# Separate running maxima for even and odd key blocks in an attention kernel, merged once a tile

**Profile.** One profiled execution on the slowest core, in us unless ns is written; L12 is line 12 of the kernel. 1 busy time (PEld: TensorE's weight loads), 2 busy tenths in 40 slices (PEclk: granted clock), 3 DMA queues, 4 the chain that ended last, 5 costly groups with the idle time before them and its releaser, 6 DMA issues. The chain is left out here.

```text
span 2654.4 us, 45760 instructions
## 1 busy us (share of the span) xinstructions
PE 2564.0 (97%) x16296; PEld 1689.2 (64%) x16296; DVE 1872.5 (71%) x2687; ACT 1312.5 (49%) x2427; POOL 1924.1 (72%) x1097
## 2 busy tenths in 40 slices
PE   4999989999999999999999999999999999999597
PEld 3888756666666666666666666666666666665385
DVE  5356457877877777777777777777777777870367
ACT  2344445555555555555555555555555555555213
POOL 1022358888877898888888988898888898888204
PEclk9999989999999999999999999999999999999798
DMA  5374655555566655555776555556765555555543
GB/s 189 92 224 165 231 138 107 119 116 116 115 141 168 152 120 113 117 121 117 148 172 155 118 118 117 112 123 145 170 151 117 116 123 117 116 112 108 172 143 127
DMA packets 192059, 361.10 MB, mean 136 GB/s; under 512 B 50402, under 2 KB 71584, under 8 KB 191840
## 3 DMA queue, kind: packets, MB, share of 16 engines
q0 software_dynamic: 55296, 201.35, 37.2%
q1 hardware_dynamic: 136544, 156.90, 18.2%
HBM read 97.48 MB, written 59.24 MB: 59 GB/s over the span
## 5 line engine op out<-in xcount | busy, mean ns | idle before, releaser
L215 DVE SCALAR_TENSOR_TENSOR p_run_max<-p_ring,p_aa_col,p_run_max 128x512 f32<-128x512 f32 x1720 | 1146.8, 743 | 341.8 <-PE p_ring L827 341.8
L935 ACT ACTIVATE p_probs_a<-p_scores 128x512 f32<-128x512 f32 x1536 | 826.4, 598 | 718.7 <-PE p_scores L880 688.3
L880 PE MATMUL p_scores<-p_q_hl,p_k_hl 64*128 64x512 f32 x6144 | 1157.4, 394 | 6.5 <-PEq L257 6.5
L1072 POOL TENSOR_TENSOR p_den_pool<-p_den_pool,p_probs_a 128x1024 f32<-128x1024 f32 x384 | 981.9, 2557 | 23.2
L880 PEld LDWEIGHTS p_scores<-p_q_hl,p_k_hl 64*128 64x128 f32 x6144 | 844.5, 185 | 145.4 <-issue 64.4
L880 PE MATMUL p_scores<-p_q_ext,p_k_ext 64*128 64x512 f32 x2048 | 700.4, 389 | 0.0
L890 PE MATMUL p_out<-p_probs_a,p_v 128*64 128x512 f32 x3072 | 685.8, 595 | 0.0
L827 PE MATMUL p_ring<-p_q_max,p_k_max 64*128 64x512 f32 x1780 | 677.5, 405 | 0.0
L1072 POOL TENSOR_TENSOR p_den_pool<-p_den_pool,p_probs_b 128x1024 f32<-128x1024 f32 x192 | 496.6, 2587 | 9.4
L890 PEld LDWEIGHTS p_out<-p_probs_a,p_v 128*64 128x64 f32 x3072 | 212.1, 137 | 413.3 <-issue 394.7
L1081 POOL DMA_DIRECT2D p_den_dma<-p_probs_a x288 | 252.5, 877 | 223.8 <-ACT p_probs_a L935 79.2
(11 more groups left out here) (129 smaller groups left out, 2038.0 us busy)
## 6 DMA issues: line engine op xcount, KB each, us to landing
p_den_dma<-p_probs_a POOLq DMA_DIRECT2D x320, 512.0 KB, 4.4
p_den_dma<-p_probs_b POOLq DMA_DIRECT2D x64, 512.0 KB, 4.6
q_scratch<-p_qk_st SPq DMA_DIRECT2D x32, 512.0 KB, 2.7
k_scratch<-p_qk_st SPq DMA_DIRECT2D x32, 512.0 KB, 3.0
p_k_hl<-k_scratch SPq DMA_DIRECT2D x32, 512.0 KB
p_q_hl<-q_scratch SPq DMA_DIRECT2D x32, 512.0 KB, 5.0
p_half<-x_in SPq DMA_DIRECT2D x8, 1024.0 KB, 11.4
v_scratch<-p_v_st SPq DMA_DIRECT2D x32, 256.0 KB, 2.2
```

The lines of the kernel that those rows point to most:

```text
L215: return nc.vector.scalar_tensor_tensor(out=run_max[:, h, :], in0=scored, scalar=own, in1=run_max[:, h, :], op0=ALU.add, op1=ALU.max)
L880: last = nc.tensor.matmul(scores[:, jt % 2, h, :], weight, moving, start=(term == 0), stop=(term == 3))
L935: nc.scalar.activation(prob(jt)[:, h, :], scores[:, jt % 2, h, :], ACT.Exp, scale=0.25).then_inc(probs_ready, 1)
L1072: nc.gpsimd.tensor_tensor(den_pool[:, slot, :, :], before, prob(jt), ALU.add).then_inc(pool_added, 1)
```

**Starting point.**

| what | value |
|---|---|
| time, median of 3 runs | 2655.11 us (2655.06 to 2656.1) |
| profiled execution: its own time; its span | 2656.28 us; 2654.4 us |
| TensorE matmul busy (PE) | 2564.0 us, 97% |
| VectorE busy (DVE) | 1872.5 us, 71% |
| GpSimd busy (POOL) | 1924.1 us, 72% |
| ScalarE busy (ACT) | 1312.5 us, 49% |
| maxima from ring banks (VectorE, line 215) | 1720 instructions, 1146.8 us, 743 ns each, idle before them 341.8 us |
| the same from score banks | 184 instructions, 128.8 us, 742 ns each |

**Computes.**

```python
q = to_tokens(conv1x1(group_norm(x), wq)); k = ...; v = ...
AA = jnp.sum(q * q, axis=-1)
qk = jnp.einsum('bid,bjd->bij', q, k)
sim = -(AA[:, :, None] + AA[:, None, :] - 2.0 * qk) * scale
attn = jax.nn.softmax(sim, axis=-1)
out = jnp.einsum('bij,bjd->bid', attn, v)
x = x + conv1x1(out, wo)
x = x + jnp.einsum('bchw,cd->bdhw', group_norm(x), tpl)
```

**Modification.** Key blocks of even number go into `run_max`, those of odd number into a new buffer `odd_max`, and `row_maxima` merges the two with one more VectorE instruction of 128 x 1024 elements. An accumulator of one head is now met again four instructions later rather than two. A maximum no longer waits for the maximum two places back on its own engine; it waits for TensorE's matmul alone, which itself had waited for the maximum three places back. Only the first blocks of each buffer, and a few others, keep a wait of their own. The first block of each parity writes its buffer with a two-operand instruction. The start of the memory is aligned to 128 bytes in place of 512, so that the new buffer fits.

```diff
+EARLY_JTS = BATCHES[LAST][1]
...
-        base = -(-nc.sbuf_base // 512) * 512
+        base = -(-nc.sbuf_base // 128) * 128
...
-        def maximum_of(jt, h, scored):
+        def maximum_of(jt, h, scored, into, first):
             own = aa_col[:, h, jt:jt + 1]
-            if jt == 0:
-                return nc.vector.tensor_scalar(run_max[:, h, :], scored, own, None, ALU.add)
-            return nc.vector.scalar_tensor_tensor(out=run_max[:, h, :], in0=scored, scalar=own,
-                                                  in1=run_max[:, h, :], op0=ALU.add, op1=ALU.max)
+            if first:
+                return nc.vector.tensor_scalar(into[:, h, :], scored, own, None, ALU.add)
+            return nc.vector.scalar_tensor_tensor(out=into[:, h, :], in0=scored, scalar=own,
+                                                  in1=into[:, h, :], op0=ALU.add, op1=ALU.max)
...
+            odd_max = at(own + 47360, "p2_odd_max", [P, 2, CH])
...
+            max_merged = sem2("p2_max_merged")
...
                             count = taken(tile, b, i, h)
                             wait(dve, max_ready, count)
-                            if first + i == 0:
-                                wait(dve, max_turned, tile + later)
-                            else:
-                                wait(dve, max_read, count - 2)
                             late = i == BATCHES[b][1] - 1
                             scored = late_bank(b, h) if late else ring_bank("max", tile, b, i, h)
-                            maximum_of(first + i, h, scored).then_inc(max_read, 1)
+                            jt, odd = first + i, (first + i) % 2
+                            fresh = jt == odd or (tile + later == 1 and jt == EARLY_JTS + 1)
+                            if jt == 0:
+                                wait(dve, max_turned, tile + later)
+                            elif jt == 1:
+                                wait(dve, max_merged, tile + later - 1)
+                            elif fresh or tile + later == 1 and jt == EARLY_JTS:
+                                wait(dve, max_read, count - 2)
+                            elif late and h == 0:
+                                wait(dve, max_read, count - 4)
+                            maximum_of(jt, h, scored, odd_max if odd else run_max, fresh).then_inc(max_read, 1)
...
                 def row_maxima(tile):
                     wait(dve, max_read, UNITS * tile)
+                    nc.vector.tensor_tensor(run_max[:, :, :], run_max[:, :, :], odd_max[:, :, :],
+                                            ALU.max).then_inc(max_merged, 1)
+                    wait(dve, max_merged, tile)
                     wait(dve, r_ready, tile)
```

More of the change, by code:

```diff
@@ L528, in take @@
                             wait(dve, first_read, index - 1)
-                            maximum_of(jt, h, bank).then_inc(first_read, 1)
+                            maximum_of(jt, h, bank, run_max, jt == 0).then_inc(first_read, 1)
                         elif kind == "next":
@@ L536, in take @@
                             wait(dve, max_read, count - 2)
-                            maximum_of(i, h, bank).then_inc(max_read, 1)
+                            maximum_of(i, h, bank, run_max, i == 0).then_inc(max_read, 1)
                         else:
```

**Effect.** The kernel now needs 0.59% more time.

| | before | after |
|---|---|---|
| time, median of 22 runs each | 2656.16 us (2654.09 to 2666.43) | 2664.23 us (2659.11 to 2693.48) |
| ratio after / before, 95% interval | | 1.0059 (1.0035 to 1.0082) |
| profiled execution: own time; span | 2656.28 us; 2654.4 us | 2666.35 us; 2664.5 us |

The change made the kernel slower, where about no change was forecast: by 8 us or 0.3% in the medians, by 0.6% in the ratio, which follows the means (2657.0 and 2672.5 us). Eight of the 22 runs after took 2684 to 2693 us, the other 14 took 2659 to 2668 us; the profiled execution is one of the 14, so what follows explains its 10 us, and not the 18 to 27 us more of the eight.

A forecast was written before the change was run, and what follows sets the result against it. TensorE was taken to set the attention stage's time, with VectorE following. Fewer waits at 0 us a tile plus a merge of likeliest about 1 us in all (up to 9 us) gave 2656 us, range 2636 to 2668.

The forecast's parts named there:

- prediction of no change: Whole kernel: 2656 us as likeliest; within 0.2% given 0.43, faster 0.30, slower 0.27.
- two effects: Attention stage: each maximum loses its second wait, 0 us a tile; a 128x1024 merge joins 31 tiles, about 1 us.
- The waits: VectorE's maxima in attention: dropping the second wait, on an operation ended about 0.57 us before, gains 0 us a tile.
- a similar operation with a scalar column and one wait: Evidence on VectorE: it lasts 0.75 us, the next follows 0.67 us later; maxima with two waits are spaced 0.66 us.
- the strongest way to a gain: Attention's score phases: maxima at 0.60 us spacing end TensorE's ring-bank waits, some 0.3 us in each of 93; 2627 us.
- The merge: VectorE, before the transpose and reduction feeding TensorE's turn: median 2.5 us fits in about 3.0 us free; likeliest sum 1 us.
- the path: TensorE's time in attention, taken to set the kernel's time; the merge adds 0 to 0.3 us a tile to it.
- a merge that did not fit: Ahead of TensorE's turn: a merge taking 3.5 us shows half a microsecond; up to 9 us in all.

**Why the prediction of no change was wrong, and where it held.**

**The main cause: the alignment.** The change makes room for the second maximum by aligning the start of the memory to 128 bytes in place of 512, and so moves every buffer to 128 bytes past a multiple of 512. This one line alone took the kernel from 2656.16 to 2666.19 us (ratio 1.0047, 1.0029 to 1.0065), against 2664.23 us and 1.0059 for the whole change; the whole change with the old alignment took 2657.75 us (1.0009, 0.9998 to 1.0019). The prediction said that the change had two effects, fewer waits and a merge, and summed only those. The third was in the diff and got no term: that is the step that failed, and the term left out was some 10 us. Its size could not have been had from the trace of before, but that its target was exposed could: GpSimd waits for the accumulating transfers of the denominators in 29 of the 32 tiles.

**How it reaches the end.** The accumulating transfers read the exponentials and add them to a sum in SBUF, 4 KB a partition; their packets took 4.2% longer after the change. They land one behind the other, and GpSimd's own additions stand between them in one queue. GpSimd's lag is the time from ScalarE's copy of a tile's result, which ends TensorE's work on it, to GpSimd's first addition of the next tile. It jumped when the next pair's keys were loaded, to 12.9 us in tile 24 before the change, and then shrank by 1.6 to 1.8 us a tile up to tile 28, to 5.1 us in the last tile. After the change it was 14.3 us in tile 24, 12.3 in tile 30 and 14.3 in the last, while GpSimd waited 26.3 us for these transfers over tiles 25 to 29 in place of 13.2. As the output stage starts only when the last denominators are summed and the last tile normalised, the last normalisation moved from 2485.09 to 2496.33 us, and the span grew from 2654.4 to 2664.5 us, while TensorE's attention tiles ended only 0.54 us later.

The lag does not stay after every load: in the pair of heads before the last, it shrank from 14.8 us to 4.6 after the change too. Nor is this the only way to the end. With the alignment alone the last normalisation came as late (2496.26 us, 11.2 us later than before), but 5.4 us of the 11.2 were TensorE's tiles ending later. Part of that has a cause that the trace shows: with a lag of up to 19.5 us VectorE waited up to 5.28 us for the transfers ahead of its sum of the denominators, the maxima behind it came late, and TensorE waited 2.4 us for ring banks.

The Trainium skill, "DMA: Bandwidth & Descriptors", section "How a descriptor splits into AXI transactions", says that a transaction has to start on a 256-byte address, and that a descriptor that begins elsewhere fetches the bytes before its start for nothing. By that page a 4 KB row fetched from 128 bytes off takes 132 beats of 32 bytes in place of 128, an estimate of 3%. The runs agree in direction and about in size: packets took 2.5% longer with the target alone aligned and the rest off, the sources among it. With the target alone off they took 1.9% longer, with all off 3.9%. Whether 256 or 512 bytes is what counts, no run here shows.

**The waits: right.** The prediction held that the second wait of a maximum, on VectorE itself, costs nothing, because a similar operation with a scalar column and one wait had about the same spacing, 0.67 us against 0.66. After the change two maxima still start every 1.32 us, and with the merge left out and the old alignment the kernel took 2657.17 us (ratio 1.0002, 0.9993 to 1.0011). For the same reason the strongest way to a gain, maxima at a spacing of 0.60 us and 2627 us in all, did not happen.

**The merge: right in size.** It was expected to take 2.5 us and to cost the path 0 to 0.3 us a tile, about 1 us in all as the likeliest. It took 2.1 us in the median, and TensorE waited for it 2.9 us in 27 tiles, 0.1 us a tile: inside the bounds, and above the likeliest sum. The same instruction added to the kernel before gave 2657.41 us (ratio 1.0016, 0.9989 to 1.0042).

**The range** of 2636 to 2668 us holds the 2664.23 us by luck: its upper end stood for a merge that did not fit, 9 us in all, and the loss came from the alignment. Its lower end lies above the 2627 us of the prediction's own strongest way to a gain.

**What stays open.** The changed kernel took 2684 to 2693 us in 8 of 22 runs, and none of them was profiled. With the old alignment none of its 11 runs was that long, and with the new alignment alone none of 8; with the merge added to the kernel before one of 11 was (2695.88 us). Why they are so long is not shown. A larger lag of GpSimd, which holds up VectorE and then TensorE as above, would fit. Which of the buffers other than the accumulation target bears the other half of the transfers' cost was not tried, and no run moved the two ends of these transfers and nothing else: that their slower packets, and not those of another transfer, keep GpSimd late is read from its waits.

**What to carry to other kernels.**

A diff that makes room for a buffer moves others: give the alignment of every transfer's source and target a term of its own in the sum, above all for transfers that wait for each other (here the target alone gave 1.9%; the source was not moved by itself). And an engine busy 72% of the time can still set the end: read how far it lags behind the engine that leads, tile by tile, and whether it has caught up when the stage closes, rather than its mean share. A second wait that has long been satisfied costs nothing here; before taking waits out, compare the spacing with an operation of the same form that has one.

**What the runs showed that was not expected.**

- Moving buffers by 384 bytes, to 128 past a multiple of 512, made packets of an accumulating SBUF transfer take 3.9% longer; with the target alone moved it was 1.9%, with all but the target 2.5%.
- The loss is no sum: 1.9% and 2.5% on the packets cost the kernel 0.07% and 0.09% in the ratio, 3.9% cost 0.47%. A lag of GpSimd that drains within the last 8 tiles or stays would explain it (5.9 and 6.4 us in the last tile against 11.8), but that is argued from one profiled execution of each.
- A lag of GpSimd of 19.5 us reached TensorE through VectorE: 5.28 us of waiting ahead of one sum of the denominators, and 2.4 us of TensorE's time in all at the ring banks.
- What lengthens a maximum to 743 ns is not the wait: in the output stage of the kernel before, an operation with a scalar column lasted 0.75 us with one wait, and the maxima themselves lasted 742 to 743 ns once they had one.
